# The first layer's experts for their own tokens alone: tokens sorted on the chip into tiles of one expert, the expert's number in a register

## What was changed

The gate's choice is ranked on the chip: two products with constant matrices count, for each token, the tokens before it with the same expert, and VectorE turns this into a row number in a table in which each expert's share is padded to a multiple of 128. GpSimd scatters the rows of `xn` by it with eight indirect transfers into `xs_d` (15 tiles of 128 rows), and one transfer reads them back. Each tile belongs to one expert, whose number TensorE loads into a register. A tile is turned, split in high and low part and multiplied by the weights at the address that the register gives; its hidden features stay in one bank, and the bias comes from one more product. The tiles' outputs are stored to `y_d`; in the next round of the loop GpSimd gathers two rows per token, and VectorE adds them with the token's weights. The shared expert stays as it was. The four last tiles of a sequence are computed in the next round. The second layer's expert weights now use the memory of the first layer's, and are loaded after the loop.

```diff
+NT = (LEN * TOPK + E * (P - 1)) // P
+TILES_A, TILES_B, TILES_C, TILES_D = range(NT - 4, NT), range(0, 4), range(4, 8), range(8, NT - 4)
...
+                def load_ids(ts):
+                    nc.tensor.load(reg[ts[0]:ts[-1] + 1], ids[0:1, ts[0]:ts[-1] + 1])
+                    for n in ts:
+                        at[n] = nc.tensor.snap(reg[n], min_val=0, max_val=(E - 1) * P)
...
+                def hidden(g, k, n):
+
+                    h = g % 2
+                    b = take()
+                    if k == 0:
+                        pe.wait_ge(xs_low.sem, xs_low.at(s, g + 1))
+                    nc.tensor.matmul(b[:, :], bias[:, bass.ds(at[n], P)], delta[:, :], start=True, stop=False)
+                    for c in range(HC):
+                        for w, xh in ((w1_hi, xsT_hi), (w1_lo, xsT_hi), (w1_hi, xsT_lo)):
+                            ins = nc.tensor.matmul(b[:, c * P:(c + 1) * P], w[:, bass.ds(at[n] * HC + c * P, P)], xh[:, h, k * P:(k + 1) * P],
+                                                   start=False, stop=(xh is xsT_lo and c == HC - 1))
+                    filled.inc(ins)
...
+                def second(y, slot, n, half=None):
...
+                    for c in range(HC) if half is None else (2 * half, 2 * half + 1):
+                        ins = nc.tensor.matmul(y, hid[:, slot, c * P:(c + 1) * P], w2[:, bass.ds(at[n] * HC + c * P, P)],
+                                               start=(c == 0), stop=(c == HC - 1))
...
-                    hidden(3 * HC)
-                    for _ in range(EARLY):
-                        second(early=True)
-                    turn_heads(0, 12)
+                for k in range(1, len(TILES_A)):
+                    hidden(0, k, TILES_A[k])
...
+                for k, n in enumerate(TILES_A):
+                    ins = second(ycol(k), SLOT_A + k, n)
+                ypsum.inc(ins)
+                if l0:
+                    turn_heads(0, G_AT)
...
-                        if i in SECOND_G:
-                            second_half(SECOND_G.index(i) % 2)
...
-                    while ypsum.n < 12:
-                        second()
...
-                    hidden(HC)
+                    pe.wait_ge(g_ids.sem, g_ids.at(s, 1))
+                    hidden_shared()
+                    load_ids(range(0, NT - 4))
+                    pe.wait_ge(xs_loaded.sem, xs_loaded.at(s, 16))
+                    turn_tiles(TILES_B)
...
-                    hidden(2 * HC)
-                    for _ in range(EARLY):
-                        second(early=True)
-                    turn_heads(1, 12 + len(U) + 12)
+                    for k, n in enumerate(TILES_B):
+                        hidden(1, k, n)
+                    turn_heads(1, L_AT)
...
+                    hidden(2, 2, TILES_C[2])
+                    hidden(2, 3, TILES_C[3])
+                    turn_tiles(TILES_D)
...
+                    for k, n in enumerate(TILES_D):
+                        hidden(3, k, n)
...
+                def combine(j):
+
+                    k, t = j // T, j % T
+                    if j == 0:
+                        v.wait_ge(y_gathered.sem, y_gathered.at(r, 16 * 2 * T))
+                    if k:
+                        v.wait_ge(combined.sem, combined.at(r, t + 1))
+                    combined.inc(nc.vector.scalar_tensor_tensor(xl[:, t, :], yg[:, k, t, :], gwn[:, k, t:t + 1],
+                                                                (xl if k else acc)[:, t, :], ALU.mult, ALU.add))
```

More of the change, by code:

```diff
@@ L103, in shape_constants @@
     put("dump", d.reshape(P, -1))
[L104 to L109 removed]
+    put("tile_at", P * np.arange(NT))
+    d = np.zeros((P, HC))
+    d[np.arange(HC), np.arange(HC)] = 1.0
+    d[32 + np.arange(HC), np.arange(HC)] = 1.0
+    put("delta", d)
+    return c
+G_AT = 1 + len(TILES_A)
+MID_AT = G_AT + len(GLOBAL_UNITS)
+L_AT = MID_AT + HC + 1 + len(TILES_B)
+TAIL_AT = L_AT + len(LOCAL_UNITS)
+RING_USES = TAIL_AT + 1 + len(TILES_C) + 1 + len(TILES_D)
 UNITS = len(GLOBAL_UNITS) + len(LOCAL_UNITS)
 ENDS = [2 * (q + 1) * (q + 2) - 1 for q in range(T)]
[L113 to L118, removed]
+SHARED_L = [2 + 2 * t + h for t in range(T) for h in range(2)]
+TILES_L = [12 + 2 * t + h for t in range(len(TILES_B)) for h in range(2)]
+COMBINE_AT, GATES_AT, MOMENTS_AT, NORM_AT, TURN_AT = 14, 22, 24, 28, 32
+LN_STEPS, VEC_STEPS, L_STEPS, SETUP_A, SETUP_B = 14, 107, 57, 11, 32
 def program(nc, a, out, seqs=SEQS, dbg=None):
@@ L212, in program @@
         cwT = sb("cwT", [E + 1, LEN])
+        gwn = sb("gwn", [P, 2, T])
+        slotn = sb("slotn", [P, 2 * T], I32)
+        slotc = sb("slotc", [P, 2 * T], I32)
+        chosen0 = sb("chosen0", [P, T, E])
+        before0 = sb("before0", [P, T + 1, E])
+        rank0 = sb("rank0", [P, T + 1, E])
+        padded = sb("padded", [P, E], I32)
+        sizes = sb("sizes", [P, E])
+        prefix = sb("prefix", [P, 4, 4 + E])
+        place = sb("place", [P, T, E])
+        rsel0 = sb("rsel0", [P, 2, T, E])
+        slotf = sb("slotf", [P, 2 * T])
+        idle = sb("idle", [P, 2, T])
+        passed = sb("passed", [P, NT, E])
+        idf = sb("idf", [P, NT])
+        ids = sb("ids", [P, NT], I32)
         xl = sb("xl", [P, T, D])
@@ L293, in at, with count_anew @@
                 return s * self.per + n
-        def count_anew():
+        def count_anew(whole=True):
             for g in S:
-                assert g.n in (0, g.per), (g.name, g.n, g.per)
+                assert not whole or g.n in (0, g.per), (g.name, g.n, g.per)
                 g.n = 0
@@ L421, in _ @@
             load(gate_b[:, :], a["L0_ffn_gate_b"].partition_broadcast(P))
[L422 to L425, removed]
+            load(w1[:, 0:E * HID].rearrange("p (e h) -> p e h", e=E), a["L0_ffn_w1"].rearrange("e d h -> d e h"))
+            load(w1[:, E * HID:(E + 1) * HID], a["L0_ffn_ws1"])
+            for row in (0, 32):
+                load(stage_b[row:row + HC, :].rearrange("c (e p) -> c e p", p=P), a["L0_ffn_b1"].rearrange("e (c p) -> c e p", p=P))
+            load(bs1[:, :], a["L0_ffn_bs1"].rearrange("(c p) -> p c", p=P))
+            load(xs_d[:, :], a["zero_rows"][0:NT * P, :])
             load(b2[0:E, :], a["L0_ffn_b2"])
@@ L483, in body @@
                 if l1:
-                    power(s - 1, l_pow_in, l_pow_out, small1[:, 1, :], small1[:, 0, :])
+                    r = s - 1
+                    pool.wait_ge(moved.sem, moved.at(s, 1))
+                    pool.wait_ge(y_stored.sem, y_stored.at(s, 16))
+                    nc.gpsimd.tensor_tensor(idle[:, 0, :], const("tok"), const("len"), ALU.add)
+                    for k in range(2):
+                        for t in range(T):
+                            y_gathered.inc(nc.gpsimd.indirect_dma_start(
+                                yg[:, k, t, :], None, y_d, bass.IndirectOffsetOnAxis(ap=slotc[:, k * T + t:k * T + t + 1], axis=0),
+                                bounds_check=NT * P - 1, oob_is_err=True), 16)
+                if l0:
+                    pool.wait_ge(g_slots.sem, g_slots.at(s, 1))
+                    if l1:
+                        pool.wait_ge(xs_loaded.sem, xs_loaded.at(s, 0))
+                    nc.gpsimd.tensor_tensor(idle[:, 1, :], const("tok"), const("len"), ALU.add)
+                    for k in range(2):
+                        for t in range(T):
+                            g_scattered.inc(nc.gpsimd.indirect_dma_start(
+                                xs_d, bass.IndirectOffsetOnAxis(ap=slotn[:, k * T + t:k * T + t + 1], axis=0), xn[:, t, :], None,
+                                bounds_check=NT * P - 1, oob_is_err=True), 16)
+                if l1:
+                    power(r, l_pow_in, l_pow_out, small1[:, 1, :], small1[:, 0, :])
                 if l0:
@@ L530, in turned_copy, with turned_tiles, gelu_tiles, gelu_shared @@
                     turned_sb.inc(nc.scalar.activation(dst, misc[:, :], ACT.Copy))
[L532 to L542, removed]
-                        act.wait_ge(filled.sem, filled.at(s, evac.n + 1))
-                        evac.inc(nc.scalar.activation(hidT[:, k % 3, c, :], ring_at(evac.n)[:, :], ACT.Gelu, bias=b1[:, e, c:c + 1],
+                def turned_tiles(h, n):
+                    act.wait_ge(filled.sem, filled.at(s, evac.n + 1))
+                    evac.inc(nc.scalar.activation(xsT_hi[:, h, 0:n * P], ring_at(evac.n)[:, 0:n * P], ACT.Copy))
+                def gelu_tiles(first, n):
+                    for k in range(first, first + n):
+                        act.wait_ge(filled.sem, filled.at(s, evac.n + 1))
+                        evac.inc(nc.scalar.activation(hid[:, k, :], ring_at(evac.n)[:, :], ACT.Gelu, scale=1.0 / W1_SCALE))
+                def gelu_shared():
+                    for c in range(HC):
+                        act.wait_ge(filled.sem, filled.at(s, evac.n + 1))
+                        evac.inc(nc.scalar.activation(hid[:, SLOT_S + c, :], ring_at(evac.n)[:, :], ACT.Gelu, bias=bs1[:, c:c + 1],
```

(120 more changed lines are left out.)

304 lines of the change are left out of this document (183 added, 121 removed).

## The computation

```python
x = L0_attn_hidden                       # (16, 512, 128)
xn = layernorm(x)
x = x + global_then_local_attention(xn) + ffn0(xn)
xn = layernorm(x)
x = x + causal_attention(xn) + ffn1(xn)  # 8 gated experts, 2 per token, capacity-limited

def ffn0(xf):
    logits = xf @ gate_w + gate_b
    top_w, top_i = top_k(logits, 2)
    gw = softmax(top_w)
    combine = (gw[:, :, None] * one_hot(top_i, 8)).sum(axis=1)
    for e in range(8):
        h = gelu(xf @ w1[e] + b1[e])                     # 128 -> 512, exact gelu
        out = out + combine[:, e:e + 1] * (h @ w2[e] + b2[e])
    return out + gelu(xf @ ws1 + bs1) @ ws2 + bs2
```

## Baseline

| | |
|---|---|
| time, median of 3 | 2561.32 us (2560.13 to 2561.42) |
| the profiled execution's own time | 2571.88 us |
| its span | 2570.1 us |
| TensorE matmul busy | 2194.1 us, 85% |
| TensorE weight load busy | 1347.7 us, 52% |
| VectorE busy | 1186.0 us, 46% |
| ScalarE busy | 1347.6 us, 52% |
| GpSimd busy | 255.8 us, 10% |
| chain that ended last | PE 53%, issue 25%, DVE 14%, ACT 4% |

### Profiler output for the unedited kernel

The page is one execution under the profiler, slowest core; times in us unless marked ns, Lnnn a source line. Parts: engine busy times, 40 slices in busy tenths (PEclk is TensorE's granted clock), DMA queues, the critical chain, the costliest instruction groups (busy, mean ns, idle before and its releaser), DMA issues.

```text
span 2570.1 us, 44353 instructions
## 1 busy us (share of the span) xinstructions
PE 2194.1 (85%) x14182; PEld 1347.7 (52%) x14182; DVE 1186.0 (46%) x4584; ACT 1347.6 (52%) x2313; POOL 255.8 (10%) x262
## 2 busy tenths in 40 slices
PE   2899888898988989899888989989888898988954
PEld 1454545556455555645555464555546455554533
DVE  3344534635454463545446354553635445353542
ACT  2656555564656556465555546555464645545500
POOL 0000010101001010100101010010101001010035
PEclk9999999999999999999999999999999999999967
DMA  6000000000000000000000000000000000000002
GB/s 172 1 5 5 1 14 1 10 5 10 5 1 14 1 11 5 11 5 1 15 1 10 5 10 5 1 15 1 11 5 10 6 1 11 5 11 5 1 17 29
DMA packets 52764, 29.33 MB, mean 11 GB/s; under 512 B 16729, under 2 KB 49378, under 8 KB 52450
## 3 DMA queue, kind: packets, MB, share of 16 engines
q1 hardware_dynamic: 45538, 23.37, 3.4%
q0 software_dynamic: 6912, 2.18, 0.7%
HBM read 16.02 MB, written 10.63 MB: 10 GB/s over the span
## 4 chain that ended last, share of the span: by engine, by line
PE 53%; issue 25%; DVE 14%; ACT 4%; POOL 2%; DMA 2%; SPq 1%; POOLq 0%; ACTq 0%; DVEq 0%
PE bank L1170 14%; PE bank L1147 9%; PE bank L1205 5%; PE bank L1194 3%; PE bank L1198 3%; PE bank L1184 2%; PE bank L1214 2%; PE bank L1253 2%; PE bank L1291 2%; PE bank L1114 1%; PE bank L1228 1%; PE bank L1345 1%; PE bank L1347 1%; PE bank L1282 1%; POOL small L473 1%
## 5 line engine op out<-in xcount | busy, mean ns | idle before, releaser
L1170 PE MATMUL bank<-w,hidT 128*128 128x128 f32 x4608 | 653.3, 283 | 36.8 <-DVE acc L853 33.3
L1170 PEld LDWEIGHTS bank<-w,hidT 128*128 128x128 f32 x4608 | 572.1, 192 | 180.4 <-issue 90.3
L562 ACT ACTIVATE probs<-bank,lift 128x512 f32<-128x512 f32 (+2 forms) x1024 | 576.4, 639 | 114.9 <-PE bank L1198 109.3
L544 ACT ACTIVATE hidT<-bank,b 128x512 f32<-128x512 f32 x576 | 371.0, 696 | 257.0 <-PE bank L1147 256.6
L853 DVE SCALAR_TENSOR_TENSOR acc<-bank,cw,acc 128x128 f32<-128x128 f32 x512 | 172.6, 347 | 500.2 <-PE bank L1170 327.4
L473 POOL TENSOR_TENSOR small<-small,consts 128x4 f32<-128x4 f32 x66 | 67.1, 1017 | 2024.1 <-DVE small L722 957.9
L1205 PE MATMUL bank<-probs,V 128*32 128x512 f32 (+2 forms) x2048 | 245.5, 551 | 0.0
L1147 PE MATMUL bank<-xnT_hi,w_hi 128*128 128x512 f16 x576 | 236.7, 411 | 0.1
L1147 PE MATMUL bank<-xnT_hi,w_lo 128*128 128x512 f16 x576 | 234.3, 407 | 0.0
L1147 PE MATMUL bank<-xnT_lo,w_hi 128*128 128x512 f16 x576 | 232.2, 403 | 0.0
L568 ACT ACTIVATE oparts<-bank 128x384 f32<-128x384 f32 (+2 forms) x160 | 82.0, 512 | 278.4 <-PE bank L1205 278.4
(11 more groups left out here) (199 smaller groups left out, 2687.9 us busy)
## 6 DMA issues: line engine op xcount, KB each, us to landing
x<-x_dram SPq DMA_DIRECT2D x17, 256.0 KB, 3.0
xn_d<-xn SPq DMA_DIRECT2D x16, 256.0 KB, 2.3
out_dram<-out_sb SPq DMA_DIRECT2D x16, 256.0 KB, 2.4
hidT<-in_L_ffn_w_dram SPq DMA_DIRECT2D x1, 2048.0 KB
slot_d<-entry,slot POOLq DMA_INDIRECT x128, 2.2
w_a<-in_L_ffn_W_dram SPq DMA_DIRECT2D x1, 1024.0 KB, 10.1
w_b<-in_L_ffn_V_dram SPq DMA_DIRECT2D x1, 1024.0 KB, 9.6
out_dram<-zero_rows_dram SPq DMA_DIRECT2D x1, 1024.0 KB, 12.1
```

What stands on the lines that cost most here:

```text
L544: evac.inc(nc.scalar.activation(hidT[:, k % 3, c, :], ring_at(evac.n)[:, :], ACT.Gelu, bias=b1[:, e, c:c + 1], scale=1.0 / W1_SCALE))
L562: evac.inc(nc.scalar.activation(probs[:, i % (3 * KVH), 0:n], b[:, 0:n], ACT.Exp, bias=lift[:, 0:1], scale=ATT_SCALE))
L1170: ins = nc.tensor.matmul(y, hidT[:, n % 3, c, t * P:(t + 1) * P], w2[:, e, c, :], start=(c == 0), stop=(c == HC - 1 and e != E))
```

## Forecast, written ahead of the run

The prediction took TensorE to bound the kernel, but not in every stage, with VectorE's chain closing the window where heads are prepared. Its terms: 2561 - 88 + 22 = 2495 us, between 2400 and 2690.

## Timing with the edit

Run time went up by 0.85%.

The changed kernel takes 2582.63 us (2580.29 to 2585.64), the kernel before 2561.3 us beside it: ratio 1.0085, 95% interval 1.0068 to 1.0102. It is slower by 21 us. The kernel before, measured again beside the experiments, took 2573.7 and 2572.0 us, so about half of the 21 us is no more than that kernel varies by from one measurement to the next: that the forecast gain did not come is clear, how much was lost is not.

The account below looks back on a forecast made before the run.

Parts of the forecast that it names:

- The second products: Second layer, whole sequence: 0.89 us per token tile, 19 now for 36, so 15 us of TensorE less per sequence.
- the sum: Per sequence, over its stages: net 5.5 us less, 88 us for 16 sequences.
- The sorted tile: First layer: some 1.3 us a tile, 20 us for fifteen, against 21 us for the 32 chunks they replace.
- Global attention: In that stage eight second-layer tiles, 7 us, go; it then meets ScalarE's 27.4 us, counted as 6 us.
- The last stage: At a sequence's end, 18.5 us of chunks and tiles become about 19 us; VectorE loses twelve additions, perhaps 1 us won.
- The stages behind VectorE's chain keep their length: While heads are prepared, VectorE's rotation and normalisation set the time: length unchanged, or 1.5 us lost to sorting.
- The end: After the last sequence, the last four tiles, their store and their gather pay back about 22 us.
- The rival: Register addresses: 0.2 us per indexed product adds 11 us in the last stage, 3 in the first; about 2700 us; slower 0.36.

## Review

### Why the prediction was wrong

**The main cause of the measured outcome.** Where a gain of 5.5 us in each of 16 sequences (88 us) was forecast, the change takes 1.4 us from a round of the loop, 19 us over 14 rounds, and adds 30 us that come once: 4.6 us of set-up, 1.8 us in the first round and 23.2 us behind the last sequence. That is the account of the profiled executions, which lie 10 us apart. A round could have gained more: TensorE is busy 196 us less over the run. Preparing the global heads and global attention became 4.6 us shorter, but other places took most of it back. Three of them were changed on the chip: the first sorted tile of a round ahead of the projection of the heads (putting it behind the projection made a round 1.65 us shorter), half clock (a granted clock of 0.50) at the start of local attention (with dummy products ahead of it a round is 1.5 us shorter), and four bias products of the experts' second layer moved into local attention (with all three mended or left out, a round is 4.5 us shorter and the kernel takes 2507.9 us). A fourth is the expert's number in a register: with the numbers fixed when the kernel is built, a round is 3.85 us shorter and the kernel takes 2527.6 us.

**The second products.** Said: 0.89 us a token tile, 19 in place of 36, so 15 us of TensorE less a sequence, of which the sum counted 6 us as time, in global attention. The duration held. How much of it is time depends on the stage: in the kernel before, with 10.7 us of such products taken out of a sequence and nothing else changed, a round became 6.35 us shorter. Up to 2.8 us of that is TensorE's idle time at the loop's jump, which went away, so the products were worth 3.6 to 6.35 us; the rest had filled waits. In global attention alone 4.6 of the 5.4 us taken out came back as time, so counting them there was sound.

**The sorted tile.** Said: 1.3 us. Measured: 0.22 + 0.67 = 0.89 us at full clock. Five turns of the heads at 0.47 us were taken for the pace of small products; they come alone behind a wait. In a full queue a product of 128 columns takes 0.67 / 12 = 0.056 us. The Trainium skill's page "TensorE: Matmul & The Clock Gate", in "Wait — 56ns, not 53.3ns?", gives 55.6 ns for such products at 2.4 GHz; this trace agrees.

**Global attention.** Said: 6 us less, until ScalarE becomes the limit, and 1.5 us lost to the sorting in the stage before. Measured: 4.6 us for both together, near the 4.5 us of the sum, but by luck: global attention gave 2.9 us and not 6, and the stage before it gained 1.7 us and lost none. ScalarE as the limit is not shown: from 1256 to 1286 us it is busy 23.1 of 30 us and TensorE 25.5. What the prediction left out is the clock. The stage now spends 12.1 us a round at half clock, against 2.2 us before, and in the kernel before with fewer second products, which spends none, it is 1.7 us shorter than in the changed kernel. Dummy products in and ahead of the stage cut the time at half clock by 102 us over the run and yet made it 1.5 us longer, so they are no remedy; what the clock costs in this stage stays open.

**The last stage.** Said: eight sorted tiles, TensorE's work about the same, 1 us won. Measured: 0.9 us, for other reasons. There are only seven tiles in it, and they are cheaper than said; with fixed expert numbers the stage is 3.3 us shorter than before the change. The registers take 2.4 us of that: a load of 1.0 to 1.2 us behind the loop's jump, when TensorE has nothing else to do, and 0.92 us in the last three tiles, which come behind a wait and take 0.93 us for their twelve products in place of the 0.67 us that they take with fixed numbers.

**"The stages behind VectorE's chain keep their length".** The prediction let every stage that waits for VectorE keep its length. This is the step that failed most. VectorE's chain starts with the projection of the heads, and the change put a sorted tile ahead of it: from the turn of `xn` to the projection it takes 3.45 us instead of 1.66. And local attention, which the sum did not name, grew from 32.85 to 35.71 us. Before, eight chunks and four second products filled TensorE's time until the local heads were ready, at a clock of 1.00; now four cheaper tiles do, TensorE stands idle for 5.6 us, and of the 6 us in which local attention begins, 5.3 us run at 0.50 (mean of 14 rounds; 0.2 us before the change). With dummy products in that idle time, the rounds that stayed at full clock took 33.8 us for local attention, those with 3.4 us at half clock 35.3 us. The kernel before with fewer products shows the same: 5.3 of the first 6 us at half clock and 1.8 us more in local attention, although nothing was taken out there. The bias products are the other part, 2.1 us between rounds with equal time at half clock: without them, and with dummy products ahead, the stage is back at 32.95 us.

**The end.** Said: 22 us. Measured: 23.2 us behind the last sequence, the right mechanism, and 6.4 us of set-up and first round that were not counted.

**The rival.** Said: if an indexed product costs 0.2 us, about 2700 us. The sign was right and the mechanism half: an address operation takes 0.046 us in the trace and hides while products queue, so it costs little or nothing in most of the fifteen tiles. In all, registers cost 3.85 us a round, not 14, of which about 2 us have a place in the trace.

So the sum's term of 5.5 us a sequence measured 1.4 us: 4.6 us won in global attention with its heads, 0.9 us in the last stage, where registers spent most of the cheaper tiles' gain, and 0.5 us ahead of local attention, less 2.9 us in local attention and 1.8 us ahead of the projection.

### What to carry to other kernels

Work that fills waits is worth less than its own time when it goes: find for each stage which engine's chain sets its length, and look at what the filler did besides, such as holding the clock into the next stage. When work is moved to the next round of a loop, see what it now stands in front of, and what the last round pays with nothing left to hide it. An address from a register cost nothing here in a full queue (a tile's twelve products took 0.67 us with and without it) and 0.26 us a tile behind a wait; loading the register before the wait ends would be the next thing to try, and was not tried.

### What the hardware showed that was not expected

The jump of the loop took TensorE 3.5 to 3.8 us (medians) with 1836, 1898, 2035 and 2071 instructions in a round and 0.2 us with 1706, and the instruction queue moved 142 to 158 packets in the long loops and 14 in the short one. On TensorE that was 2.8 us of idle time a round in the kernel before and none in the short loop, for as little as 8% more instructions (1836 against 1706). The Trainium skill's page "Runtime: NRT & Kernel Launch", section "Instruction fetch mechanics", says that a taken branch whose target is outside the window of fetched pages forces a fetch before execution goes on; the runs agree. The same section of the Trainium skill gives TensorE room for 2048 instructions; here the long jump began somewhere between 1706 and 1836, in kernels that differ in more than their length.

Dummy products that hold the clock paid in one place and not in another: 26 in TensorE's idle time ahead of local attention gained 1.5 us a round, 25 in and ahead of global attention lost 1.0 us. In local attention each us at half clock made the stage 0.44 us longer.
